# One-hot rows of a four-layer graph network: narrow comparisons with one tensor input in place of wide ones with two

**Trace summary.** How to read it: one execution, slowest core, us unless ns; L and a number is a source line. 1 busy time by engine, 2 the same in 40 slices (tenths; PEclk the granted TensorE clock), 3 DMA queues, 4 the chain that set the end, 5 groups by cost and what they waited for, 6 DMA issues and landing times.

```text
span 5598.2 us, 118686 instructions
## 1 busy us (share of the span) xinstructions
PE 3981.9 (71%) x24117; PEld 2960.6 (53%) x24118; DVE 3607.6 (64%) x10778; ACT 2009.8 (36%) x6684; POOL 3990.7 (71%) x3352
## 2 busy tenths in 40 slices
PE   3666299984377777775777777777773788888884
PEld 3666288874255555553455555555552455555553
DVE  6888866655544444445655555555554788888886
ACT  1332122111111111111666665656662344444443
POOL 4666877774277777775588888888883577777771
PEclk6555555555555555555898888888886999999997
DMA  5776255652322222221244444444443445544451
GB/s 133 216 213 195 78 176 178 175 167 82 94 75 73 72 73 73 73 73 50 21 36 36 35 36 35 35 36 35 36 36 72 136 134 134 135 134 133 133 135 42
DMA packets 396080, 536.73 MB, mean 96 GB/s; under 512 B 86434, under 2 KB 273900, under 8 KB 396001
## 3 DMA queue, kind: packets, MB, share of 16 engines
q0 software_dynamic: 213152, 301.19, 28.4%
q1 hardware_dynamic: 134897, 125.62, 7.5%
q10 hardware_dynamic: 47952, 109.14, 6.5%
HBM read 408.63 MB, written 127.00 MB: 96 GB/s over the span
## 4 chain that ended last, share of the span: by engine, by line
POOL 36%; DMA 23%; issue 19%; DVE 10%; PE 8%; ACT 3%; SPq 1%; DVEq 1%; ACTq 0%; POOLq 0%
POOL ACCB L470 15%; POOL GR L462 14%; DMA acc_dram<-GR,ARENA 13%; POOL acc_dram L479 5%; DMA ARENA<-p_dram,SRCI 4%; POOL ARENA L496 2%; DMA g_dram<-GR 2%; PE WIDE L738 2%; DMA GR<-h_dram,SRCI 2%; DVE ARENA L1051 2%; PE WIDE L720 2%; DVE T L1051 2%; DVE ARENA L1592 1%; ACT GR L826 1%; DVE SS L1570 1%
## 5 line engine op out<-in xcount | busy, mean ns | idle before, releaser
L479 POOL DMA_INDIRECT acc_dram<-GR,ARENA x830 | 1283.3, 1546 | 349.2 <-ACT GR L826 222.1
L462 POOL DMA_INDIRECT GR<-h_dram,SRCI x830 | 949.0, 1143 | 331.9 <-issue 240.4
L496 POOL DMA_INDIRECT ARENA<-p_dram,SRCI x830 | 864.8, 1042 | 302.8 <-issue 158.4
L470 POOL DMA_INDIRECT ACCB<-h_dram,SRCI x830 | 864.2, 1041 | 274.9 <-issue 252.1
L667 PE MATMUL WIDE<-ACCB 128*128 128x128 f32 x1660 | 635.2, 492 | 332.8 <-DMA ACCB<-h_dram,SRCI 283.1
L826 ACT ACTIVATE ACCB<-WIDE (+2 forms) x1667 | 642.5, 385 | 385.5 <-PE WIDE L797 329.7
L738 PE MATMUL WIDE<-ACCB 128*128 128x128 f32 x3320 | 596.5, 309 | 234.8 <-issue 234.8
L738 PEld LDWEIGHTS WIDE<-ACCB 128*128 128x128 f32 x3320 | 541.5, 220 | 391.3 <-issue 283.4
L784 PE MATMUL WIDE<-W1es,GR 128*128 128x320 f32 x1660 | 633.2, 464 | 147.0 <-DVE ARENA L1051 116.6
L1501 DVE SCALAR_TENSOR_TENSOR ACCB<-WIDE,ARENA,ACCB 128x128 f32<-128x128 f32 x1660 | 567.5, 350 | 192.4 <-ACT ACCB L959 162.6
L629 PE MATMUL WIDE<-ACCB 128*128 128x128 f32 x1660 | 567.8, 492 | 140.1 <-DVE ACCB L1051 102.2
(11 more groups left out here) (324 smaller groups left out, 6563.5 us busy)
## 6 DMA issues: line engine op xcount, KB each, us to landing
T<-pairs_dram ACTq DMA_DIRECT2D x167, 320.0 KB
g_dram<-GR SPq DMA_DIRECT2D x166, 320.0 KB
ACCB<-g_dram ACTq DMA_DIRECT2D x166, 320.0 KB
ARENA<-src_rows_dram SPq DMA_DIRECT2D x166, 160.0 KB, 3.1
GR<-h_dram,SRCI POOLq DMA_INDIRECT x830
ACCB<-h_dram,SRCI POOLq DMA_INDIRECT x830, 3.0
acc_dram<-GR,ARENA POOLq DMA_INDIRECT x830
GR<-in_attr SPq DMA_DIRECT2D x830, 16.0 KB
```

What stands on the lines that cost most here:

```text
L462: pool.indirect_dma_start(GR[:, q, :], None, h_dram[:, :], row_of(j)).then_inc(landed[q], 16)
L470: pool.indirect_dma_start(GX[:, q, :], None, h_dram[:, :], row_of(j)).then_inc(l1_landed[q], 16)
L479: pool.indirect_dma_start(acc_dram[q % NACC][:, :], bass.IndirectOffsetOnAxis(ap=SCI[:, j:j + 1], axis=0), GR[:, q, :], None, compute_op=A ...
L496: pool.indirect_dma_start(HC3[:, j % RING3, :], None, p_dram[:, :], bass.IndirectOffsetOnAxis(ap=SRCI[:, j:j + 1], axis=0)).then_inc(lande ...
```

**Starting point.**

- span of the profiled execution (its own time): 5598.2 us
- median of the timed runs: 5595.82 us
- busy: PE, DVE, ACT, POOL: 3981.9, 3607.6, 2009.8, 3990.7 us
- gathers of layers 0, 1 and 3 (L462, L470, L496), 830 each, mean: 1143, 1041, 1042 ns
- DVE's wide one-hots: layers 0 and 1 together, layer 3, LOA0: 332 x 826, 166 x 825, 166 x 819 ns
- chain that ended last: POOL 36%, DMA 23%, issue 19%, DVE 10%, PE 8%

**Task.**

```python
out = jax.ops.segment_sum(h[src] * alpha[..., None], dst, num_segments=n)          # layer 0, attention
...
agg = jax.ops.segment_sum(norm[:, None] * h[row], col, num_segments=N)             # layer 1
...
out = jax.ops.segment_sum(msg, row, num_segments=n)                                # layer 2
...
h = jax.nn.gelu(_layernorm(msg_in @ W1 + b1, g1, be1), approximate=False)          # layer 3
agg = jax.ops.segment_sum(h @ W2 + b2, col, num_segments=x.shape[0])
```

**Change tried.** Each wide comparison, `tensor_tensor` over five slots with both inputs broadcast, becomes five `tensor_scalar` comparisons of 128 columns, each with one column of DLC (or LOC) as its per-partition scalar; the last of the five raises the semaphore. The buffers, waits and the other operations stay. `ts1(out, a, s, op)` is `v.tensor_scalar(out, a, s, None, op)`; `tt` is `v.tensor_tensor`. GROUP, HALF and MS are 5.

```diff
@@ layer 0
-                tt(OH01[:, h * HALF:(h + 1) * HALF, :], iotab[:, :].unsqueeze(1).broadcast_to(column),
-                   DLC[:, bass.ds(at, GROUP)].unsqueeze(2).broadcast_to(column), ALU.is_equal).then_inc(ev("l0_onehot"), 1)
-                tt(LOA0[:, h, :, :], iotab[:, :].unsqueeze(1).broadcast_to(column),
-                   LOC[:, bass.ds(at, GROUP)].unsqueeze(2).broadcast_to(column), ALU.is_equal)
+                for k in range(GROUP):
+                    last = ts1(OH01[:, h * HALF + k, :], iotab[:, :], DLC[:, bass.ds(at + k, 1)], ALU.is_equal)
+                last.then_inc(ev("l0_onehot"), 1)
+                for k in range(GROUP):
+                    ts1(LOA0[:, h, k, :], iotab[:, :], LOC[:, bass.ds(at + k, 1)], ALU.is_equal)
@@ layer 1
-                tt(OH01[:, h * HALF:(h + 1) * HALF, :], iotab[:, :].unsqueeze(1).broadcast_to([P, HALF, P]),
-                   DLC[:, bass.ds(i * RING + h * HALF, HALF)].unsqueeze(2).broadcast_to([P, HALF, P]),
-                   ALU.is_equal).then_inc(ev("l1_onehot"), 1)
+                for k in range(HALF):
+                    last = ts1(OH01[:, h * HALF + k, :], iotab[:, :], DLC[:, bass.ds(i * RING + h * HALF + k, 1)], ALU.is_equal)
+                last.then_inc(ev("l1_onehot"), 1)
@@ layer 3
-                tt(OHX[:, q // MS % 2, :, :], iotab[:, :].unsqueeze(1).broadcast_to([P, MS, P]),
-                   DLC[:, bass.ds(i * RING3 + q, MS)].unsqueeze(2).broadcast_to([P, MS, P]), ALU.is_equal).then_inc(ev("l3_onehot"), 1)
+                for k in range(MS):
+                    last = ts1(OHX[:, q // MS % 2, k, :], iotab[:, :], DLC[:, bass.ds(i * RING3 + q + k, 1)], ALU.is_equal)
+                last.then_inc(ev("l3_onehot"), 1)
```

**Effect.** The kernel now needs 1.7% less time.

The changed kernel takes 5506.73 us in the median of four runs (5500.24 to 5518.38), against 5603.15 us for the kernel before in the same comparison: a ratio of 0.9831 (95% interval 0.981 to 0.985), about 96 us faster. The profiled execution spans 5501.7 us.

A forecast was written before the change was run, and what follows sets the result against it. GpSimd's gathers were taken to set the pace in layers 1 and 3. Savings of 63 us (layer 1), 41 us (layer 3) and 33 us (layer 0) sum to 137 us, giving 5460 us, 8 in 10 between 5400 and 5550 us.

The forecast's parts named there:

- Layer 1, that most of 0.45 us per group comes off: In layer 1 VectorE's added work hides and gathers lose most of their stall: 0.38 us x 166 = 63 us saved.
- The price of a narrow comparison: Nearest one-input row takes 350 ns, so five take at most 1.75 us, 0.92 us more VectorE work per group.
- Layer 3, 41 us as half of the gain: In layer 3 added work just fits VectorE's idle time, VectorE shares the pace; half credited, 0.25 us x 166 = 41 us.
- Layer 0, 33 us: In layer 0 two of three wide operations go; half the gathers after the start gain 0.4 us, 83 x 0.4 = 33 us.
- the sum of 137 us: Total saving forecast for layers 1, 3 and 0: 63, 41 and 33 us.
- The strongest way to the other side: Layers 0 and 3 VectorE-bound: 133 us lost against 63 saved, about 5665 us; slower by over 0.5% given 0.05.
- The prediction's rule of one stall per wide operation: In layers 1 and 3 each group of five gathers seems to pay 0.45 us because the two-input comparison holds one up.

**Why the prediction was right, and which of its terms failed.**

The main cause of the measured outcome: GpSimd's gathers set the pace of layers 1 and 3, and the wide VectorE comparison with two SBUF inputs held up a gather that started beside it. In the kernel before, the gather beside the 0.82 us comparison took 1.39 us instead of 0.94 us, about once per group of five (153 of the 830 gathers of layer 1 took more than 1.2 us). In the changed kernel none of layer 1 did; the gathers lost 70.0 us of busy time in layer 1 and 41.7 us in layer 3, and the two stages became shorter by just these amounts (1126.4 to 1056.3 us and 1116.4 to 1074.7 us). Layer 0's last gather came 14.6 us later; the three add up to 97 us, and the profiled spans differ by 96.5 us. The timed kernel went from 5603.15 to 5506.73 us.

Two runs, one for each half of the change, show that length alone stalls nothing, and that a second input alone does in layer 3 but hardly in layer 1. A single wide one-input comparison of 0.88 us left the gathers at means of 948 ns (layer 1) and 984 ns (layer 3), and the kernel, which then lacks the one-hots of four slots in five, took 5479.45 us. Five narrow comparisons with two tensor inputs brought the stall of layer 3 back (1037 ns; 1042 ns before the change, 992 ns with it) but not that of layer 1 (967 ns; 1041 ns before, 957 ns with the change), and the kernel took 5530.37 us. So in layer 1 either half of the change would have removed nearly the whole stall, and in layer 3 it took the one-input form. The Trainium skill states in "SBUF — State Buffer", section "Who interferes with whom", that a VectorE instruction with two SBUF inputs contends with a GpSimd instruction that reads SBUF. By that rule the gathers, which read their indices from SBUF, should wait; the traces agree for the wide comparison, with 1.39 us against 0.94 us, and show next to no wait for the narrow ones of layer 1.

Point by point:

- Layer 1, that most of 0.45 us per group comes off and VectorE's added work hides: right. 63 us were expected, 70 measured; VectorE is busy 104.9 of 200 us after, 91.1 before.
- The price of a narrow comparison, at most 350 ns from the nearest one-input row: too high. It takes 297 to 299 ns in the mean, and neighbours overlap, so five take 1.06 to 1.27 us together, against the 1.75 us used as a bound and 0.82 us for the wide one. The term was a safe bound and a poor estimate.
- Layer 3, 41 us as half of the gain, because VectorE would come to share the pace: the size was right (41.7 us), the reason only in part, so that the close agreement is partly luck. In a window of 200 us VectorE is busy 185.4 us with 155 gathers, before it was 171.1 with 148: 5.98 against 5.78 us per five gathers, 0.20 us added and not 0.92, while five gathers take 6.45 us. It isn't full. What kept the gain from being whole shows in the gathers: their mean is still 992 ns against a median of 947 ns. Other two-input operations are left there. Counted in the trace, the gathers of layer 3 took 39.6 us more in sum than 0.945 us each; 27.0 us of that fell on gathers that began beside the normalisation's scaling, and 6.9 us on those beside a product of 128x480. No run took these out.
- Layer 0, 33 us: this term failed. Its step was that, with two of three wide two-input operations gone, half of the groups would save a gather's stall (83 x 0.4 us). The gathers did not speed up: from 900 to 1100 us GpSimd started 122 in place of 135, with a mean of 1341 ns in place of 1190, and over a longer stretch, from 720 to 1280 us, 367 in place of 382, where two more kernels with the same layer 0 started 381 and 378. Stalls became fewer but longer: in that longer stretch 175 gathers took more than 1.2 us before the change and 115 after, but 102 of those 115 took more than 1.65 us, and none had before. Of the four two-input operations of a group two remained, the 0.29 us comparison of tile numbers and the 0.82 us product with the messages. They stand in a row, and a gather that met the first waited for both (1.83 us). With the first of them moved ahead of the narrow operations, no gather of that stretch took more than 1.65 us, 147 gathers started from 900 to 1100 us and the kernel took 5440.59 us. With layer 0 put back to wide operations it took 5485.11 us, so layer 0's part of the change gained nothing; whether it cost up to some 20 us or nothing isn't settled, as equal code placed the last gather anywhere within 18 us. The missing 33 us, and the 14.6 us by which layer 0 ended later in this profile, are why the sum of 137 us overshot the 96 us measured, though layer 1 gave 7 us more than its term.
- The strongest way to the other side, narrow operations that don't overlap and make layers 0 and 3 bound by VectorE, didn't come: they overlap, and VectorE kept idle time in both (164.3 and 185.4 us busy of 200).

The prediction's rule of one stall per wide operation had to be mended too. With five narrow two-input comparisons, layer 3 had a gather of 2.25 us that outlasted six two-input operations in a row, while in layer 1 the same five hardly delayed one (mean 967 ns). So the stall can last for a whole unbroken run of such operations, but needn't: in layer 0 the same two operations stood in a row before the change as well, and no gather from 720 to 1280 us took more than 1.65 us then. What decides whether a gather gets in between isn't shown by these runs.

**What to carry to other kernels.**

Where GpSimd's indirect DMAs set the pace, compare the longest of them with the median and look in the timeline at what VectorE runs beside the long ones: a long operation with two SBUF inputs, or a run of them, is a suspect, and a form with a per-partition scalar can pay off even where it keeps VectorE busy longer. Removing some of these operations isn't enough if the others stand next to each other: put one-input work, or a wait, between them, and count how many gathers start in a fixed stretch. Judge such a change by stage, from first to last gather, since here two stages gained and a third did not.

**What the runs showed of the hardware that was not expected.**

- A one-input comparison of 640 columns from bf16 to f32 took 873 to 879 ns, a little more than the two-input one (825 to 826 ns): the scalar form brought no speed to the wide operation, and only the gathers gained.
- A gather's stall can reach past the operation it met: 1.30 us through six two-input operations in a row, 0.89 us through two.
- An addition with one input in SBUF and one in PSUM delayed no gather: in layer 3 of the changed kernel the 234 gathers that began beside it took 0.947 us in the mean.
- Moving one operation of 0.29 us within a group, with no work removed, took 66 us (1.2%) off the kernel.
